# One graph-transformer layer on one core: normalization of the first row tiles moved three tiles ahead, both mixing halves taken per row tile, second gated weight slab staged whole and rounded by ScalarE and VectorE

**Profile.** How to read it: one execution, slowest core, us unless ns; L and a number is a source line. 1 busy time by engine, 2 the same in 40 slices (tenths; PEclk the granted TensorE clock), 3 DMA queues, 4 the chain that set the end, 5 groups by cost and what they waited for, 6 DMA issues and landing times.

```text
span 1074.8 us, 13196 instructions
## 1 busy us (share of the span) xinstructions
PE 1007.3 (94%) x4932; PEld 845.0 (79%) x4932; DVE 559.2 (52%) x1020; ACT 289.0 (27%) x546; POOL 171.8 (16%) x219
## 2 busy tenths in 40 slices
PE   4768999999999998999999999989999997999998
PEld 3657887888887996977777688658777996999886
DVE  4766668678755585875111544652377310124244
ACT  5465223123224242231212321130033310135300
POOL 8010101001002004031120000100520007046100
PEclk9879999999999998999999999989999998999999
DMA  8120312102102013121030455363442102012053
GB/s 311 41 74 5 82 27 87 47 16 74 46 14 92 3 47 102 48 88 70 19 103 13 128 180 178 131 216 115 155 147 94 67 1 79 1 40 59 1 182 143
DMA packets 47037, 89.30 MB, mean 83 GB/s; under 512 B 16484, under 2 KB 19920, under 8 KB 46952
## 3 DMA queue, kind: packets, MB, share of 16 engines
q1 hardware_dynamic: 38472, 59.76, 17.0%
q0 software_dynamic: 8480, 28.45, 8.6%
HBM read 63.94 MB, written 23.76 MB: 82 GB/s over the span
## 4 chain that ended last, share of the span: by engine, by line
PE 77%; DVE 10%; POOL 5%; ACT 4%; issue 3%; DMA 1%; POOLq 0%; DVEq 0%; SPq 0%; ACTq 0%
PE PS L1300 8%; PE PS L1302 8%; PE PS L1301 8%; PE PS L1408 8%; PE PS L1409 8%; PE PS L1410 8%; PE PS L1466 4%; PE PS L1468 4%; POOL ring L401 4%; PE PS L1339 3%; PE PS L1490 3%; PE PS L1489 3%; PE PS L1488 3%; PE PS L1534 2%; PE PS L1536 2%
## 5 line engine op out<-in xcount | busy, mean ns | idle before, releaser
L1300 PE MATMUL PS<-ring,act_t 128*128 128x512 f32 (+1 forms) x480 | 196.9, 410 | 4.4 <-POOL ring L401 4.4
L1302 PE MATMUL PS<-ring,act_t 128*128 128x512 f32 (+1 forms) x480 | 192.0, 400 | 0.0
L1301 PE MATMUL PS<-ring,act_t 128*128 128x512 f32 (+1 forms) x480 | 191.8, 400 | 0.0
L1408 PE MATMUL PS<-act_t,ring 128*128 128x416 f32 (+1 forms) x432 | 162.8, 377 | 14.7 <-POOL ring L401 12.1
L1409 PE MATMUL PS<-act_t,ring 128*128 128x416 f32 (+1 forms) x432 | 154.4, 357 | 0.0
L1410 PE MATMUL PS<-act_t,ring 128*128 128x416 f32 (+1 forms) x432 | 153.9, 356 | 0.0
L1300 PEld LDWEIGHTS PS<-ring,act_t 128*128 128x128 f32 (+1 forms) x480 | 90.9, 189 | 28.7 <-POOL ring L401 7.4
L1302 PEld LDWEIGHTS PS<-ring,act_t 128*128 128x128 f32 (+1 forms) x480 | 90.5, 188 | 22.8
L1301 PEld LDWEIGHTS PS<-ring,act_t 128*128 128x128 f32 (+1 forms) x480 | 90.9, 189 | 21.4 <-issue 0.5
L1408 PEld LDWEIGHTS PS<-act_t,ring 128*128 128x128 f32 x432 | 83.0, 192 | 22.7 <-POOL ring L401 15.3
L1409 PEld LDWEIGHTS PS<-act_t,ring 128*128 128x128 f32 x432 | 83.1, 192 | 4.4 <-issue 3.6
(11 more groups left out here) (185 smaller groups left out, 1719.6 us busy)
## 6 DMA issues: line engine op xcount, KB each, us to landing
stage<-in_wslices_dram POOLq DMA_DIRECT2D x60, 256.0 KB, 3.0
stage_x<-in_wslices_dram POOLq DMA_DIRECT2D x36, 256.0 KB, 3.1
xr<-x_d SPq DMA_DIRECT2D x27, 256.0 KB, 3.2
phin_d<-phiq SPq DMA_DIRECT2D x8, 625.0 KB, 3.2
xrow<-in_x_dram SPq DMA_DIRECT2D x9, 512.0 KB, 3.6
xh<-in_x_dram SPq DMA_DIRECT2D x18, 256.0 KB
x_d<-xh SPq DMA_DIRECT2D x18, 256.0 KB
x_d<-xr SPq DMA_DIRECT2D x18, 256.0 KB, 2.1
```

What stands on the lines that cost most here:

```text
L1300: pe.matmul(out_ap, node_rows(0, k, t), ring[:, slot(k0 + k), 0, :], start=(k == 0), stop=False)
L1301: pe.matmul(out_ap, node_rows(1, k, t), ring[:, slot(k0 + k), 0, :], start=False, stop=False)
L1302: ins = pe.matmul(out_ap, node_rows(0, k, t), ring[:, slot(k0 + k), 1, :], start=False, stop=(k == KD - 1))
L1408: pe.matmul(out_ap, w[0], x_t[:, 0, k, o:o + n], start=(k == 0), stop=False)
```

**Old kernel.**

| what | value |
|---|---|
| median of three runs | 1076.46 us |
| profiled execution, own time | 1076.82 us |
| its span | 1074.8 us |
| TensorE matmul busy | 1007.3 us (94%) |
| VectorE / ScalarE / GpSimd busy | 559.2 / 289.0 / 171.8 us |
| mean granted TensorE clock | 0.972 |
| DMA | 89.30 MB, mean 83 GB/s |

**Task.**

```python
# x: 1250 x 1024 float32; 41250 edges (src, dst), sorted by dst, self loops included
def gnn(xn):                       # degree-normalized neighbour sum
    deg = segment_sum(1, dst); dinv = rsqrt(deg)
    h = xn @ W
    return relu(segment_sum(h[src] * (dinv[src] * dinv[dst])[:, None], dst) + b)

def mix(q):                        # linear attention, 16 heads of 64
    Q, K, V = q @ Wq.T + bq, q @ Wk.T + bk, q @ Wv.T + bv
    phi = lambda a: elu(a) + 1
    S = einsum('bhki,bhkj->bhij', phi(K), V); Z = phi(K).sum(-2)
    ctx = einsum('bhqi,bhij->bhqj', phi(Q), S) / (phi(Q) . Z + 1e-6)
    return ctx @ Wo.T + bo

def ffn(x):                        # ternary weights, hidden width 512
    h = silu((x @ w1.T) * s1) * ((x @ w2.T) * s2)
    h = gelu((h @ h1.T) * sh1); h = gelu((h @ h2.T) * sh2)
    return (h @ w3.T) * s3

xn = layernorm(x)
x = x + gnn(xn) + mix(xn)
out = x + ffn(layernorm(x))
```

**Modification.** The change has four parts. In the first steps the statistics and the finish of a tile's normalization are issued three tiles ahead, in the middle of a step; the edge list is cut in parts for steps 1 to 5; TensorE waits for a tile's halves singly; three of the first eight lo parts go from GpSimd to VectorE, and GpSimd's first eight reloads come after all eight slices. The mixing products take both halves of a tile before the next tile, so that the residual rows pass through memory once, whole. Staging of the second gated slab (slices 72 to 79) uses ten buffers, and slices 66 to 71 and 74 to 79 get hi from ScalarE and lo from VectorE. Output products wait only for the hidden chunk that they read.

```diff
 HI_ACT = 64
 LO_POOL = 10
 LO_DVE = 40
+SECOND = 72
+BY_HAND = (*range(66, 72), *range(74, 80))
+LO_FIRST = (3, 5, 7)
...
-    u += [("mix", 0, t) for t in range(NT)]
-    u += [("mix", 1, t) for t in range(NT)]
+    u += [("mix", half, t) for t in range(NT) for half in range(2)]
...
         def stage_slot(n):
-            return n % STAGE_A if n < HI_ACT else n % STAGE_B
+            if HI_ACT <= n < SECOND:
+                return n % STAGE_B
+            return n % STAGE_A if n < HI_ACT else (n - SECOND) % STAGE_A
...
         def loads_freed_by(n):
             uses = stage_uses[stage_slot(n)]
             i = uses.index(n) + 1
-            return uses[i:i + 1]
+            return [m for m in uses[i:i + 1] if not n < SECOND <= m or stage_slot(m) < STAGE_B]
...
+            def xr_load(t):
+                b = t % XR_BUFS
+                if t >= XR_BUFS:
+                    sp.wait_ge(x2_stored[b], 16 * (t // XR_BUFS))
+                    sp.wait_ge(xn_ready, NT + t - XR_BUFS + 1)
+                sp.dma_start(xr[0:rows(t), b, :], xrows(x1_d, t)).then_inc(xr_in[b], 16)
...
-            for i in range(2 * NT):
-                half, t = divmod(i, NT)
-                wait_read(sp, UNIT["mix", half, t])
-                cols = slice(half * 512, half * 512 + 512)
-                sp.dma_start(x2_d[t * P:t * P + rows(t), cols], xr[0:rows(t), i % XR_BUFS, cols]).then_inc(
-                    (x2_stored if half else x2h_stored)[i % 2], 16)
-                if i + XR_BUFS < 2 * NT:
-                    xr_load(i + XR_BUFS)
+            for t in range(NT):
+                wait_read(sp, UNIT["mix", 1, t])
+                sp.dma_start(xrows(x2_d, t), xr[0:rows(t), t % XR_BUFS, :]).then_inc(x2_stored[t % XR_BUFS], 16)
+                if t + XR_BUFS < NT:
+                    xr_load(t + XR_BUFS)
...
             def weights(n):
-                if n >= HI_ACT:
+                if n >= HI_ACT and n not in BY_HAND:
                     weight_hi(pool, nc.gpsimd.tensor_copy, n)
-                if n < LO_POOL or n >= LO_DVE:
+                if n < LO_POOL and n not in LO_FIRST or LO_DVE <= n and n not in BY_HAND:
                     weight_lo(nc.gpsimd, n)
+                if n >= KD:
+                    reload(n)
+
+            def reload(n):
                 for m in loads_freed_by(n):
                     pool.wait_ge(w_ready, n + 1)
                     load(m)
...
-            for n in range(8):
+            for n in range(KD):
...
+            for n in range(KD):
+                reload(n)
             pool.wait_ge(score_ready, 1)
             nc.gpsimd.partition_all_reduce(sall[:], smax[:], P, RMAX).then_inc(bounds_max, 1)
             for n in range(8, 42):
...
-            for n in range(HI_ACT, len(slices)):
+            for n in range(HI_ACT, HI_ACT + 2):
+                weights(n)
+            pool.wait_ge(ph_lo, 3 * KD)
+            wait_full(pool, UNIT["m", 1, KD - 1])
+            for n in range(SECOND + STAGE_B, SECOND + STAGE_A):
+                load(n)
+            for n in range(HI_ACT + 2, len(slices)):
                 weights(n)
...
             for step in range(40):
                 r = rows(step % NT)
-                if step < 8:
-                    ln_root(step + 2)
-                    ln_apply(step + 2)
                 if step < 9:
                     transposed_hi(step + 1)
+                if step == 0:
+                    ln_root(2)
+                if step < 8:
+                    ln_apply(step + 2)
...
+                if step < 7:
+                    ln_root(step + 3)
...
             for t in range(NT):
+                if t == NT - 1:
+                    act.wait_ge(w_ready, BY_HAND[0])
+                    for n in BY_HAND[0:6]:
+                        hi(n)
                 ln_root(NT + t)
                 if t >= 1:
                     transposed_hi(NT + t - 1)
...
+                if i == 5:
+                    act.wait_ge(w_ready, BY_HAND[6])
+                    for k in BY_HAND[6:]:
+                        hi(k)
                 wait_read(act, UNIT["b", f, c])
                 nc.scalar.activation(hid_t[:, 0, f, o:o + n], hb[:, i % 2, 0:n], ACT.Copy).then_inc(hid_hi, 1)
...
-            def edge_list():
+            def edge_keys():
...
             transposed_lo(0)
+            weight_lo(dve, LO_FIRST[0])
             ln_finish(1)
-            edge_list_at = 2
+            for n in LO_FIRST[1:]:
+                weight_lo(dve, n)
+            dve.wait_ge(x_in[0], 32)
+            ln_stats(2)
+            edge_parts = {1: edge_keys, 2: edge_constants, 3: edge_ranges, 4: edge_scores, 5: edge_most, 8: edge_bounds}
             dve_more = None
             for step in range(40):
                 s, t = divmod(step, NT)
                 r = rows(t)
                 b = step % 2
-                if step < 8:
-                    dve.wait_ge(x_in[step % 2], 16 * ((step + 2) // 2 + 1))
-                    ln_stats(step + 2)
-                    ln_finish(step + 2)
                 if step < 9:
                     transposed_lo(step + 1)
-                if step == edge_list_at:
-                    edge_list()
-                if step == 8:
-                    edge_bounds()
+                if step == 0:
+                    ln_finish(2)
+                if step in edge_parts:
+                    edge_parts[step]()
...
                 link(dve.tensor_tensor(kb[0:r, b, :], PS[0:r, bank(u), 0:256], kvb[0:r, s % 2, 0:256], ALU.add))
                 dve.tensor_scalar(kmin[0:r, b, :], kb[0:r, b, :], 0.0, None, ALU.min).then_inc(kmin_ready, 1)
+                if step < 7:
+                    dve.wait_ge(x_in[(step + 3) % 2], 16 * ((step + 3) // 2 + 1))
+                    ln_stats(step + 3)
...
                     dve.tensor_tensor(z, z, phik[0:r, b, :], ALU.add).then_inc(ksum_ready, 1)
+                if step < 7:
+                    dve.wait_ge(ksum_ready, step + 1)
+                    ln_finish(step + 3)
...
+
+            for i in range(EARLY_PIECES + 4, 3 * KD):
                 ph_rest(i)
+            mix_bias(0)
             for t in range(NT):
-                mix_bias(t)
-                if t == 0:
-                    for i in range(EARLY_PIECES + 8, 3 * KD):
-                        ph_rest(i)
-                mix_out(t)
-            mix_bias(NT)
-            for t in range(NT):
-                mix_out(NT + t)
+                mix_out(0, t)
+                if t == NT - 1:
+                    for n in BY_HAND[0:6]:
+                        weight_lo(dve, n)
+                mix_out(1, t)
+                for half in range(2):
+                    wait_read(dve, UNIT["mix", half, t])
                 ln_stats(NT + t)
                 if 1 <= t < NT - 1:
                     transposed_lo(NT + t - 1)
                 ln_finish(NT + t)
                 if t + 1 < NT:
-                    mix_bias(NT + t + 1)
+                    mix_bias(t + 1)
...
                 o, n = CHUNKS[c]
                 ua, ub = UNIT["a", f, c], UNIT["b", f, c]
+                if i == 5:
+                    for k in BY_HAND[6:]:
+                        weight_lo(dve, k)
                 wait_read(dve, ua)
...
-            def gemm_rows(u, t, k0, first, last):
+            def gemm_rows(u, t, k0, first, last, fresh=False):
 
                 b = open_unit(u)
                 out_ap = PS[0:rows(t), b, :]
                 for k in range(KD):
+                    if fresh and k % 4 == 0:
+                        pe.wait_ge(tr_lo, 2 * t + 1 + k // 4)
+                    if fresh and t == 0 and k == 4:
+                        transpose_tile(1)
                     if first:
                         pe.wait_ge(w_ready, slice_ready(k0 + k))
...
-                if step < 9:
+                if 1 <= step < 9:
...
-                if s == 0:
-                    pe.wait_ge(tr_lo, 2 * (t + 1))
-                gemm_rows(UNIT["kv", s, t], t, KV0 + KD * s, t == 0, t == NT - 1)
+                gemm_rows(UNIT["kv", s, t], t, KV0 + KD * s, t == 0, t == NT - 1, s == 0)
...
             for t in range(NT):
                 pe.wait_ge(ph_lo, pieces_before(t))
                 mix(0, t)
-            for p in range(KD):
-                wait_read(pe, UNIT["m", 1, p])
-            for t in range(NT):
+                if t == 0:
+                    for p in range(KD):
+                        wait_read(pe, UNIT["m", 1, p])
                 mix(1, t)
                 if t >= 1:
                     transpose_tile(NT + t - 1)
...
-            pe.wait_ge(g_lo, 24)
             for t in range(NT):
+                pe.wait_ge(g_lo, 12 + KH * (1 + sum(t * P + rows(t) > CHUNKS[c][0] for c in (1, 2))))
                 for h in range(2):
```

More of the change, by code:

```diff
@@ L318, in build @@
         ph_lo = sem("ph_lo")
-        xr_in = [sem(f"xr_in{i}") for i in range(2 * NT)]
-        x2_stored = [sem(f"x2_stored{i}") for i in range(2)]
-        x2h_stored = [sem(f"x2h_stored{i}") for i in range(2)]
```

(54 more changed lines are left out.)

**Predicted.** TensorE was taken to bound the kernel, with gains where it starves or runs at a low clock: 17 + 2 + 10 + 2.5 = 31.5 us off 1076.5 us, giving 1045 us, range 1034 to 1057 us.

**After the run.** Run time went down by 3.5%.

The changed kernel takes 1039.0 us (median of four runs, 1037.94 to 1040.99) against 1076.82 us, a ratio of 0.9651 with a 95% interval of 0.9635 to 0.9668. The forecast was 1045 us with a range of 1034 to 1057 us. The profiled execution took 1039.58 us, its span is 1037.8 us against 1074.8 us, and the mean granted clock went from 0.972 to 0.984. TensorE's matmul time fell from 1007.3 to 997.2 us, although the count is 4932 in both: less of it ran at the lower clock.

What follows compares the result with a forecast made beforehand.

Steps and rivals of the forecast that it cites:

- The first steps: Opening steps: normalizing ahead and splitting the edge list feed TensorE, 12 us; faster weights 5 us; together 17 us.
- VectorE would hold back 10 of some 22 us: First steps: VectorE's 14 us of work per 20 us bounds some steps with edge parts; 12 of some 22 us credited.
- 5 us from faster weights at the start: Kernel start: later loads and three remainders moved from GpSimd to VectorE ready the slices sooner, 5 us.
- Splitting the edge list: First steps: the edge list no longer stands in one block; counted within the 12 us, without its own size.
- Mixing: Mixing stage: one pass removes about 3 us of small waits, hand-rounded slices delay the last tile about 1 us; net 2 us.
- Second gated slab: Gated products, second slab: 59 missing matmuls are 11 us; ScalarE and VectorE rounding at TensorE's pace brings 10 us back.
- Output: Output products: the single 1.9 us wait for the last hidden chunk goes, with the low clock behind it; 2.5 us.
- The way to be slower: Slabs and early steps: in-order lists block, staged loads come late, VectorE eats the early gain; about 1082 us, slower chance 0.02.
- the three later terms: Stages after the first steps: mixing net 2 us, second gated slab 10 us, output 2.5 us.

**Why the prediction was right, and where its steps missed.**

The main cause of the gain is that TensorE no longer starves in the first ten steps, because a tile's normalization was taken out of the chain that feeds the next product. These steps brought 20.3 of the 37.0 us by which the profiled span shrank. With only this order put back (statistics and scaling two tiles ahead, at the head of a step), the kernel took 1060.7 us instead of 1039.0, and step 10 began at 109.6 us, as in the kernel before (108.9 us). About 13 of the 20 us come from the order even with the edge list in one block; the other 7 come only when the list is spread as well. The second cause is the rounding of the second gated slab, 11.1 us: with only that given back to GpSimd the kernel took 1051.7 us.

- **The first steps** (forecast: 12 us of starvation removed and 5 us by faster weights; measured: 20.3 us together). The direction and the mechanism were right, the split was not: almost all of it is the removed starvation. How the old order starved TensorE can be followed in two views of the kernel before, the chain that ended last and then TensorE's timeline, in the step that began at 71.8 us:

```profile
72.87 0.71 DVE stats L868
73.60 0.71 DVE stats L868
...
76.19 1.24 ACT xn L650
77.43 0.49 ACT act_t L657
77.95 0.52 DVE act_t L898
78.56 0.68 DVE act_t L898
```

```profile
79.38 1.07 PE L1286 MATMUL PS<-ident,xn 128*128 128x128 f32 x8 [1.33 <-DVE act_t L898]
```

  VectorE and ScalarE take their lists in order, so the hi and lo parts of the tile that the next product needs (77.43 to 79.24 us) stood behind the normalization of a tile that nobody needed yet. With the statistics in the middle of a step and the scaling behind the hi parts, a step takes 6.9 us instead of 8.4.
- **The forecast that VectorE would hold back 10 of some 22 us** was too careful. VectorE is indeed the limit of two steps (7.8 and 8.3 us long, with VectorE busy 18.15 of 20 us), yet these cost only 2.2 us beyond 6.9 us each. Its 14 us of work in 20 had been bound by waits, not by work.
- **The forecast of 5 us from faster weights at the start** failed. The slices are ready at 18.4 us instead of 24, but step 1 begins only 1.2 us earlier (0.3 to 0.4 us in three other kernels with this start), since the next transposes wait for the normalization of tile 2, which VectorE starts after its last slice. With the old start put back alone the kernel took 1040.8 us, and step 10 began at 89.2 us, within the 88.5 to 89.9 us of kernels with the new start. Three waits of at most 1.2 us for slices then stood in place of one of 2.3 us for the normalization.
- **Splitting the edge list** was forecast only as a part of the early gain. It is worth 6 to 7 us, but only with the normalization ahead: as one block again, with the normalization ahead, the kernel took 1045.4 us and TensorE waited 4.3 us once for VectorE. Spread over the steps with the normalization in its old place, it brought nothing: step 10 began at 109.6 us.
- **Mixing** (forecast: 3 us gained, 1 us lost at the last tile). Measured: 4.5 us gained and 1.8 us lost, net 2.7 us. The loss came where it was expected: VectorE and ScalarE round six slices before they normalize the last tile, and its transposes wait 1.6 us; the six kernels with this rounding lose 1.8 to 3.4 us there. The order of the halves was not put back by itself, so its cause is argued and not shown; its 4.5 us are read from the two traces (124.4 us from the first mixing to the first gated product before, 119.9 us after), and 3.3 of them are five waits for a normalization that are gone. With the first slab's slices on GpSimd the kernel took 1039.05 us, the same: a 1.2 us wait for a slice came instead.
- **Second gated slab** (forecast 10 us, measured 11.1 us). Before, TensorE waited four times for slices that GpSimd alone rounded, 7.0 us in all, and ran at a lower granted clock behind it. The gain was counted from the matmuls missing in the two slow stretches, 59 at 0.187 us, and less than all was credited; all of it came. It comes from the rounding alone: with GpSimd rounding staged data 10.9 us went again, and with four staging buffers instead of ten, but ScalarE and VectorE rounding, the slab's stretch took the same 18.2 us. One step was wrong, though it did not change the outcome: the two engines were said to round a slice in the time that TensorE uses one up. ScalarE and VectorE, side by side, take 0.6 and 0.8 us per slice, and TensorE 0.56 us to use one up. It suffices because they begin (864.3 us) before TensorE reaches the slab (868.0 us). GpSimd needs 2.8 us for both parts and a load issue. The same subtraction of 128x512 takes 1.28 us on GpSimd and 0.69 us on VectorE in this trace, 1.9 times as long. The Trainium skill, "GPSIMD Engine Reference", section 3.1, puts a two-input float32 operation (an add of 2048 elements) at 1.96 times VectorE's time; the trace agrees.
- **Output** (forecast 2.5 us, measured 3.6 us). The term was mis-sized in its clock part: the idle time is the 1.9 us of the forecast, and the lower clock behind it costs as much again. With the single wait put back (and four staging buffers) the kernel took 1042.8 us, and the stretch from the last hidden product to the end 3.8 us more.
- **The way to be slower** (in-order lists blocking each other at the slabs) did happen in small, 1.8 us at the last mixing tile, and nowhere else in this trace.

The total was forecast 6 us too high, well inside its range: the start was over-credited by about 5 us, the steps behind it under-credited by about 8, and the three later terms by about 1 us each. That the sum came this close is in part the first two misses cancelling.

**What to carry to other kernels.**

When engines take their lists in order, ask of each operation ahead of a needed one whether anybody waits for it yet; here moving one such group behind its neighbour was worth more than any other part of the change. Spreading a block of side work paid only once the main chain had slack, so the order of two such changes hides what each is worth: test them singly and together. Compare the time that a helper needs per slice with the time that TensorE takes to use one up; where it is longer, as with GpSimd's 2.8 against 0.56 us here, staging the data ahead did not help; two faster engines that began before TensorE arrived did.

**What the runs showed of the hardware.**

- A short wait can cost more than its idle time. The 1.9 us wait at the output cost 3.8 us, and the 6.8 us of waits at the second slab cost 10.9 us, with the granted clock at 0.94 and 0.83 in the stretch behind. It need not: the transposes of the last mixing tile waited 1.58 us in the changed kernel, and the first gated pair took 1.8 us longer than before at a granted clock of 1.00. In the kernel with the second slab back on GpSimd, with the same code there, they waited 1.66 us, the clock fell (granted 0.96 from 800 to 820 us and 0.95 from 820 to 840 us), and the pair took 3.4 us longer. Its matmuls of 418 columns started 0.35 us apart for about 3 us and then 0.19 us:

```profile
818.83 0.55 PE L1437 MATMUL PS<-act_t,ring 128*128 128x418 f32 x1
819.18 0.55 PE L1438 MATMUL PS<-act_t,ring 128*128 128x418 f32 x1
...
822.09 0.35 PE L1438 MATMUL PS<-act_t,ring 128*128 128x418 f32 x1
822.28 0.35 PE L1439 MATMUL PS<-act_t,ring 128*128 128x418 f32 x1
```

- After the wait of 2.31 us at 23.8 us in the changed kernel, matmuls of 512 columns start 0.43 us apart, and from 28.5 us on 0.23 us. The rows are of its chain that ended last (start, us, what):

```profile
25.64 0.43 PE PS L1340
26.07 0.43 PE PS L1338
...
28.52 0.23 PE PS L1338
28.75 0.23 PE PS L1339
```

  These are the two levels of TensorE's clock, 1.2 and 2.4 GHz (granted 0.60 from 24 to 28 us, 0.97 from 28 to 32 us). The Trainium skill, "TensorE: Matmul & The Clock Gate", Part 1, gives the distance from start to start as 426.7 ns and 215.7 ns for 512 columns. The first agrees; the second is 0.23 us here, and the measurement decides.
- Kernels with identical first steps reached step 10 up to 1.4 us apart, and the stretch from there to the mixing stage differed by up to 2.2 us with the same code, while the mixing stage repeated to 0.2 us and the output to 0.1 us.
